# The subln scale of a fused attention-and-FFN kernel: one inverse root in place of an inverse root and a product

## The chip, the cores and the metric

The kernel runs on one core of one Trainium2 chip. The metric is the device time of one execution in microseconds (us); times between two runs of one kernel are medians. The engines are called by the names of the profile: PE is TensorE's matmul, PEld its weight load, DVE is VectorE, ACT is ScalarE, POOL is GpSimd, SP is SyncE (its queue, SPq, issues most transfers).

## What is computed

The input x has 8 batches of 256 tokens by 512 channels. A time-mixing recurrence (wkv) over the tokens is added to x, and then a gated FFN with ternary weights and 8-bit activations. The change lies in the FFN:

```python
gate = bit_linear(x, w_gate)
up = bit_linear(x, w_up)
activated = up * jnp.square(jax.nn.relu(gate))
activated = subln(activated, subln_weight)
return bit_linear(activated, w_down)

def subln(x, g):
    var = jnp.mean(jnp.square(x), axis=-1, keepdims=True)
    return x * jax.lax.rsqrt(var + LN_EPS) * g
```

`bit_linear` quantises each token's row to 8 bits by its largest absolute value, and each weight matrix to -1, 0, 1 by its mean absolute value. The kernel multiplies the integers and brings in the scales afterwards. So the activated rows that it holds lack a factor for each token: kappa, which is the cube of the row's input scale times a constant of the two weight matrices. The true row is kappa times the held one.

## The kernel before

A batch is two tiles of 128 tokens (s = 0, 1); a tile of batch b is written (b, s). I is 2048, the width of the FFN, and is worked through in four chunks of 512. The program of each engine is written out by hand, call by call, in an order that is fixed when the kernel is built; the engines meet at semaphores. There is no planner. A loop over batches 1 to 5 stands in the middle of each engine's program, with batch 0 ahead of it (interleaved with the weights, which are summed, rounded and made ternary by all of DVE, ACT and POOL) and the last two batches behind it.

The way of one tile through the FFN:

- `gate_up` (PE, lines 405 and 413): two times four matmuls a chunk. ACT takes relu and square of the gate, DVE multiplies with up (`act_chunk`, line 923), POOL multiplies with the subln weights (`act_g_chunk`, line 1312).
- ACT sums the squares of the row into `sumsq` (`sum_squares`, line 646), DVE takes the row's largest absolute value after `act_g_chunk` (`abs_max`, line 928).
- `kappa` (POOL, lines 1277 to 1290) works on both tiles of a batch at once: 128 x 2 numbers. It reads `mx2`, which DVE wrote in `ln2_scale_max` (line 900), and the constant `c_gu` of the weights.
- `rstd3` (POOL, lines 1319 to 1330) works on one number a token. From `sumsq` and kappa squared it makes the scale `rho` of the row.
- DVE works out the quantising scale from `rho` and the maximum (`q_max`, `q_recip`, `q_set`, lines 981 to 992), POOL quantises the row (`quant`, line 1348), PE transposes it (`turn_q`, line 431), ACT copies it out of PSUM, and PE multiplies with w_down (`down`, line 445). DVE adds the result to the residual stream (`final`, line 1001), with a scale `osc` that POOL makes (`final_scale`, line 1339).

What the next batch needs runs beside it: `divide` (POOL, line 1294) ends the recurrence of a batch, PE transposes its result (`turn_y`, line 375) and DVE adds it to x (`residual`, line 884); `rstd1` and `rstd2` (POOL, lines 1249 to 1262) are the inverse roots of two layer norms.

`mx2` has one buffer. DVE may write it for batch b + 1 once `kappa` of batch b has read it for the last time; `ln2_scale_max` therefore waits for a count of `kappa_step`, a semaphore that each step of `kappa` raises by one.

## Time and profile before

| | |
|---|---|
| median of 3 runs | 262.36 us (262.31 to 262.39) |
| the profiled execution, its own time | 262.24 us |
| its span in the trace | 260.4 us, 4104 instructions |
| busy: PE | 210.1 us, 81% |
| busy: DVE | 226.6 us, 87% |
| busy: ACT | 234.3 us, 90% |
| busy: POOL | 209.3 us, 80% |

The span is what the trace covers; the execution's own time is 1.84 us longer. Starts below are counted from the start of the span. A share of busy time is an average over stages: weights and batch 0 until about 80 us, the loop until about 208 us, then the last two batches. An entry "[1.81 <-POOL ...]" behind an instruction is the idle time of its engine just before it, and what ended it.

### The profile page before, as it was taken

Reading aid. Unit: us, or ns where it says so; the run is one execution under the profiler, and the core shown is the slowest. Engines: PE = TensorE matmul, PEld = TensorE weight load, DVE = VectorE, ACT = ScalarE, POOL = GpSimd, SP = SyncE. Lnnn points to the kernel's source line nnn. Section 1 sums busy time; section 2 is a strip of 40 time slices with the busy share of each in tenths; the row PEclk is TensorE's granted clock in tenths of the full one; section 3 lists DMA queues with packets and bytes.
Section 4 is the critical chain, followed back from the end, with each engine's and each line's share of the span. In section 5 each row is a group of like instructions: output and inputs, shape, how many; then the busy total and the mean of one; then the engine's idle time right before and its main releaser. Section 6 shows DMA issues by size and latency. Waiting matters only on the chain.

```text
span 260.4 us, 4104 instructions
## 1 busy us (share of the span) xinstructions
PE 210.1 (81%) x1238; PEld 112.2 (43%) x1238; DVE 226.6 (87%) x376; ACT 234.3 (90%) x378; POOL 209.3 (80%) x281
## 2 busy tenths in 40 slices
PE   0112326596599989998999899989998999999985
PEld 0111212242245544554455445544654445444544
DVE  5888989999999999999999999999988866595681
ACT  5589999999999999999999999999999989798930
POOL 1305999989999988998899889989987899989720
PEclk9999999979999999999999999999999999999999
DMA  6999999240003012301140204010101010100112
GB/s 226 393 387 377 387 387 399 87 165 26 0 0 89 35 44 78 105 20 63 60 122 0 87 37 122 3 40 0 43 0 42 0 44 1 40 3 0 40 43 81
DMA packets 15637, 26.54 MB, mean 102 GB/s; under 512 B 896, under 2 KB 5376, under 8 KB 15488
## 3 DMA queue, kind: packets, MB, share of 16 engines
q1 hardware_dynamic: 15328, 26.22, 28.5%
q8 instruction: 10, 0.16, 0.3%
q10 hardware_dynamic: 288, 0.07, 0.1%
q14 instruction: 11, 0.09, 0.1%
HBM read 22.09 MB, written 4.19 MB: 101 GB/s over the span
## 4 chain that ended last, share of the span: by engine, by line
PE 64%; POOL 17%; DMA 5%; issue 4%; SPq 3%; DVE 3%; ACT 2%; POOLq 0%; DVEq 0%
PE ps_out L445 18%; PE ps_gu L405 18%; PE ps_gu L413 17%; PE ps_turn_q L431 5%; DMA v_in<-ctx_v 5%; POOL stage_b L1312 4%; POOL wu L1362 3%; SPq L288 3%; PE ps_y L375 2%; POOL ratio L1294 2%; PE ps_wkv L366 2%; POOL stage_b L1354 2%; POOL wg L1362 1%; ACT xq_t L610 1%; PE ps_turn_q L392 1%
## 5 line engine op out<-in xcount | busy, mean ns | idle before, releaser
L1312 POOL TENSOR_TENSOR stage_b<-stage_b,subln_b 128x512 f32<-128x512 f32 x63 | 80.1, 1290 | 0.6
L405 PE MATMUL ps_gu<-wg,xq_t 128*128 128x512 bf16 x256 | 67.4, 387 | 5.6 <-DVE stage_b L923 4.2
L413 PE MATMUL ps_gu<-wu,xq_t 128*128 128x512 bf16 x256 | 67.2, 386 | 1.3 <-POOL wu L1362 1.1
L445 PE MATMUL ps_out<-wd,stage_q 128*128 128x512 f16 x240 | 54.3, 379 | 0.4 <-DVE out_sb L1001 0.4
L923 DVE TENSOR_TENSOR stage_b<-ps_gu,relu_sq 128x512 f32<-128x512 f32 x64 | 43.6, 683 | 9.7 <-ACT relu_sq L642 7.5
L638 ACT ACTIVATE relu_sq<-ps_gu 128x512 f32<-128x512 f32 x64 | 37.8, 593 | 3.7 <-PE ps_gu L405 3.6
L642 ACT ACTIVATE relu_sq<-relu_sq 128x512 f32<-128x512 f32 x63 | 39.3, 628 | 0.6
L413 PEld LDWEIGHTS ps_gu<-wu,xq_t 128*128 128x128 bf16 x256 | 25.3, 100 | 33.2 <-issue 2.2
L928 DVE TENSOR_REDUCE am<-stage_b 128x1 f32<-128x2048 f32 x15 | 34.1, 2274 | 3.4 <-POOL stage_b L1312 3.4
L864 DVE TENSOR_TENSOR_SCAN hist<-decay_row,ps_wkv 128x1024 f32<-128x1024 f32 x16 | 36.5, 2279 | 0.2
L620 ACT ACTIVATE stage_q<-ps_turn_q 128x1024 f16<-128x1024 f16 x31 | 31.7, 1021 | 5.4 <-PE ps_turn_q L431 4.5
L405 PEld LDWEIGHTS ps_gu<-wg,xq_t 128*128 128x128 bf16 x256 | 23.1, 99 | 28.6 <-DVE stage_b L923 4.8
L445 PEld LDWEIGHTS ps_out<-wd,stage_q 128*128 128x128 f16 x240 | 23.2, 98 | 28.2 <-DVE out_sb L1001 0.6
L1348 POOL TENSOR_SCALAR stage_q<-stage_b,s 128x2048 f16<-128x2048 f32 x15 | 29.6, 1972 | 2.9 <-DVE s L992 1.7
L646 ACT ACTIVATE trash<-stage_b 128x2048 bf16<-128x2048 f32 x15 | 28.7, 1911 | 0.8 <-DVE stage_b L923 0.8
L366 PE MATMUL ps_wkv<-ident,e_tok 128*128 128x128 f32 x64 | 11.6, 312 | 15.1 <-ACT e_tok L583 10.4
L431 PE MATMUL ps_turn_q<-ident,stage_q 128*128 128x128 f16 x248 | 18.9, 219 | 5.8 <-ACT xq_t L610 3.9
L875 DVE SCALAR_TENSOR_TENSOR ratio<-ps_wkv,bonus,hist 128x512 f32<-128x512 f32 x32 | 22.5, 744 | 0.1
L431 PEld LDWEIGHTS ps_turn_q<-ident,stage_q 128*128 128x128 f16 x248 | 15.8, 98 | 12.0 <-issue 5.9
L1294 POOL TENSOR_TENSOR ratio<-ratio 128x1024 f32<-128x1024 f32 x8 | 18.9, 2363 | 1.0 <-ACT ratio L630 1.0
L366 PEld LDWEIGHTS ps_wkv<-ident,e_tok 128*128 128x128 f32 x64 | 9.1, 163 | 17.9 <-issue 9.6
L1001 DVE SCALAR_TENSOR_TENSOR out_sb<-ps_out,osc,x 128x512 f32<-128x512 f32 x15 | 11.2, 750 | 4.3 <-PE ps_out L445 3.4
(111 smaller groups left out, 345.3 us busy)
## 6 DMA issues: line engine op xcount, KB each, us to landing
x_in<-x SPq DMA_DIRECT2D x8, 512.0 KB, 3.7
v_in<-ctx_v SPq DMA_DIRECT2D x8, 512.0 KB, 4.5
stage_a<-w_gate_t SPq DMA_DIRECT2D x4, 1024.0 KB, 11.9
stage_b<-w_up_t SPq DMA_DIRECT2D x4, 1024.0 KB, 14.1
out<-out_sb SPq DMA_DIRECT2D x15, 256.0 KB, 2.1
stage_q<-w_down_t SPq DMA_DIRECT2D x2, 1024.0 KB, 14.4
stage_a<-w_down_t SPq DMA_DIRECT2D x2, 1024.0 KB, 9.0
subln_b<-subln SPq DMA_DIRECT2D x1, 1024.0 KB, 12.4
```

What stands on the lines that cost most here:

```text
L405: last = pe.matmul(gate_bank(g)[:, :], xq_t[:, b.parity, k, s * P:(s + 1) * P], wg[:, k, j * CH:(j + 1) * CH], start=(k == 0), stop=(k == ...
L413: last = pe.matmul(up_bank(g)[:, :], xq_t[:, b.parity, k, s * P:(s + 1) * P], wu[:, k, j * CH:(j + 1) * CH], start=(k == 0), stop=(k == KT ...
L431: last = pe.transpose(ps_q[:, i, :], q16[:, s, m * P:(m + 1) * P], ident16[:, :])
L445: last = pe.matmul(ps_out[:, :], q_t[:, s, m, :], wd[:, m, :], start=(m == 0), stop=(m == IT - 1))
L620: sc.activation(q_t[:, s, h * IT // 2:(h + 1) * IT // 2, :], ps_q[:, :, :], ACT.Copy, bias=-ROUND16)\
L638: sc.activation(relu_sq[:, j % 2, :], gate_bank(g)[:, :], ACT.Relu).then_inc(relu_done, 1)
L642: sc.activation(relu_sq[:, j % 2, :], relu_sq[:, j % 2, :], ACT.Square).then_inc(square_done[j], 1)
L864: ve.tensor_tensor_scan(hist[:, half, 1:], decay_row[:, half, :, :, :].rearrange("p i k t -> p (i k t)"), ps_wkv[:, :, :].rearrange("p i c ...
L923: ve.tensor_tensor(act[:, s, j * CH:(j + 1) * CH], up_bank(g)[:, :], relu_sq[:, j % 2, :], ALU.mult).then_inc(act_done, 1)
L928: ve.tensor_reduce(am3[:, s:s + 1], act_g[:, s, :], AX_X, ALU.max, apply_absolute_value=True)\
L1312: pool.tensor_tensor(act_g[:, s, c], act[:, s, c], subln_b[:, c], ALU.mult).then_inc(act_g_done, 1)
L1348: pool.tensor_scalar(q16[:, s, :], act_g[:, s, :], s2[:, s:s + 1], ROUND16, ALU.mult, ALU.add)\
```

## The change

With S = sumsq and K = kappa, rho was K / sqrt(K * K * S / I + eps). It is now 1 / sqrt(S / I + eps / K^2), the same number, scaled throughout by a power of two (`RHO_SCALE`), which the quantising steps take out again. kappa itself is no longer made. In its place `kappa` makes eps / K^2 at once: K is a constant times the cube of `mx2`, so eps / K^2 is the power -6 of `mx2` times a constant `c_m`, which needs a cube root of `c_gu`, once.

- `kappa`: a multiplication with `c_m` and a minimum, then a power: two steps a batch, where there were four. For batch 0 two more steps stand ahead of them: the cube root of `c_gu` (a power of 128 x 1) and its product with a constant.
- `rstd3`: a multiply-add with the tile of eps / K^2, then the power -0.5, whose result is rho: two steps a tile, where there were three.
- Two more memsets at the start of POOL's program, for the exponents 1/3 and -6.
- `ln2_scale_max` waits for the first of kappa's two steps, as before for the second of four.

```diff
+RHO_SCALE = 2.0 ** 30
+M_MAX = 1e5
...
 def ln2_scale_max(b, s):
-                    ve.wait_ge(kappa_step, 4 * b.n - 2)
+                    ve.wait_ge(kappa_step, 2 * b.n - 1)
...
 def q_max(b, s):
-                ve.tensor_scalar(mb[:, c], am3[:, c], rho[:, c], CLIP_EPS, ALU.mult, ALU.max)\
+                ve.tensor_scalar(mb[:, c], am3[:, c], rho[:, c], CLIP_EPS * RHO_SCALE, ALU.mult, ALU.max)\
...
 def kappa(b):
                 for s in range(SL):
                     pool.wait_ge(ln2_step[s], 5 * b.n + 3)
-                pool.tensor_tensor(kap_part[:, :], mx2[:, :], mx2[:, :], ALU.mult).then_inc(kappa_step, 1)
-                pool.wait_ge(kappa_step, 4 * b.n + 1)
-                pool.tensor_tensor(kap_cube[:, :], kap_part[:, :], mx2[:, :], ALU.mult).then_inc(kappa_step, 1)
                 if b.n == 0:
                     pool.wait_ge(gu_scale_step, 2)
-                pool.wait_ge(kappa_step, 4 * b.n + 2)
-                pool.tensor_scalar(kap[:, b.parity, :], kap_cube[:, :], c_gu[:, 0:1], 1.0, ALU.mult, ALU.mult)\
-                    .then_inc(kappa_step, 1)
-                pool.wait_ge(kappa_step, 4 * b.n + 3)
-                pool.tensor_tensor(kap2[:, b.parity, :], kap[:, b.parity, :], kap[:, b.parity, :], ALU.mult)\
-                    .then_inc(kappa_step, 1)
+                    pool.tensor_tensor(c_root[:, :], c_gu[:, :], third_power[:, :], ALU.pow).then_inc(c_m_step, 1)
+                    pool.wait_ge(c_m_step, 1)
+                    pool.tensor_scalar(c_m[:, :], c_root[:, :], (RHO_SCALE * SUBLN_EPS ** -0.5) ** (1.0 / 3.0), 1.0,
+                                       ALU.mult, ALU.mult).then_inc(c_m_step, 1)
+                    pool.wait_ge(c_m_step, 2)
+                pool.tensor_scalar(m6[:, :], mx2[:, :], c_m[:, 0:1], M_MAX, ALU.mult, ALU.min).then_inc(kappa_step, 1)
+                pool.wait_ge(kappa_step, 2 * b.n + 1)
+                pool.tensor_tensor(eps3[:, b.parity, :], m6[:, :], neg_six[:, :], ALU.pow).then_inc(kappa_step, 1)
...
 def rstd3(b, s):
                 c = slice(s, s + 1)
-                pool.wait_ge(kappa_step, 4 * b.n + 4)
+                pool.wait_ge(kappa_step, 2 * b.n + 2)
                 pool.wait_ge(sumsq_done, SL * b.n + s + 1)
-                pool.tensor_scalar(ve3[:, c], sumsq[:, c], kap2[:, b.parity, c], SUBLN_EPS * I, ALU.mult, ALU.add)\
-                    .then_inc(var_done, 1)
+                pool.tensor_scalar(ve3[:, c], sumsq[:, c], 1.0 / (I * RHO_SCALE ** 2), eps3[:, b.parity, c],
+                                   ALU.mult, ALU.add).then_inc(var_done, 1)
                 pool.wait_ge(var_done, SL * b.n + s + 1)
-                pool.tensor_tensor(r3[:, c], ve3[:, c], neg_half[:, 0:1], ALU.pow).then_inc(rstd_done, 1)
-                pool.wait_ge(rstd_done, SL * b.n + s + 1)
-                pool.tensor_scalar(rho[:, c], r3[:, c], kap[:, b.parity, c], float(I) ** 0.5, ALU.mult, ALU.mult)\
-                    .then_inc(rho_done, 1)
+                pool.tensor_tensor(rho[:, c], ve3[:, c], neg_half[:, 0:1], ALU.pow).then_inc(rho_done, 1)
...
             pool.memset(neg_half[:, :], -0.5).then_inc(halves_set, 1)
+            pool.memset(third_power[:, :], 1.0 / 3.0).then_inc(halves_set, 1)
+            pool.memset(neg_six[:, :], -6.0).then_inc(halves_set, 1)
```

The rows below are GpSimd's program from `kappa` of batch 0 to the first instruction behind `rstd3` of tile (0, 0). Ahead of it stands the inverse root of tile (1, 0), behind it the rounding of a part of w_down. Names are cut of their numbers (ve, r and mx are ve3, r3 and mx2). Before:

```order
L1280 TENSOR_TENSOR kap_part<-mx 128x2
L1282 TENSOR_TENSOR kap_cube<-kap_part,mx 128x2
L1286 TENSOR_SCALAR kap<-kap_cube,c_gu 128x2
L1289 TENSOR_TENSOR kap<-kap 128x2
L1249 TENSOR_SCALAR ve<-mv 128x2
L1251 TENSOR_TENSOR r<-ve,neg_half 128x2
L1253 TENSOR_TENSOR nb<-mv,r 128x2
L1255 TENSOR_SCALAR nb<-nb 128x2
L1312 TENSOR_TENSOR stage_b<-stage_b,subln_b 128x512 x3
L1324 TENSOR_SCALAR ve<-sumsq,kap 128x1
L1327 TENSOR_TENSOR r<-ve,neg_half 128x1
L1329 TENSOR_SCALAR rho<-r,kap 128x1
```

With the change, on the same engine, in the same stretch:

```order
L1285 TENSOR_TENSOR c_root<-c_gu,third_power 128x1
L1287 TENSOR_SCALAR c_m<-c_root 128x1
L1290 TENSOR_SCALAR m<-mx,c_m 128x2
L1292 TENSOR_TENSOR eps<-m,neg_six 128x2
L1252 TENSOR_SCALAR ve<-mv 128x2
L1254 TENSOR_TENSOR r<-ve,neg_half 128x2
L1256 TENSOR_TENSOR nb<-mv,r 128x2
L1258 TENSOR_SCALAR nb<-nb 128x2
L1314 TENSOR_TENSOR stage_b<-stage_b,subln_b 128x512 x3
L1326 TENSOR_SCALAR ve<-sumsq,eps 128x1
L1329 TENSOR_TENSOR rho<-ve,neg_half 128x1
L1353 TENSOR_SCALAR stage_a<-stage_a,w_inv 128x2048
```

In batch 0, four small instructions stand where four stood, two of them powers; `rstd3` is one shorter. In `kappa` of every other batch the first two of the four are missing. No other instruction has changed its place on any engine.

## Rows read from the trace of the kernel before

**Rows 1.** Busy time by stage: stretch, its length, PE, PEld, DVE, ACT, POOL; clock, DMA.

```profile
55.00:82.00 27.00, 21.56 (x122) 10.68 (x121) 26.34 (x41) 26.68 (x41) 24.94 (x35) 1.00 0.06 20
82.00:208.00 126.00, 122.11 (x748) 65.82 (x746) 119.94 (x201) 122.10 (x211) 113.32 (x160) 1.00 0.16 51
```

**Rows 2.** List of waits, 82 to 208 us: total us, times, longest.

```profile
PE ps_turn_q L431 <- ACT xq_t L610: 3.9, 5, 0.8
```

**Rows 3.** Chain that ended last, in order of time, 49 to 83 us.

```profile
78.73 2.33 POOL ratio L1294
...
81.37 0.66 PE ps_y L375 x4
```

**Rows 4.** Timeline, TensorE, 70 to 82 us: start, duration, instruction.

```profile
70.97 0.62 PE L431 MATMUL ps_turn_q<-ident,stage_q 128*128 128x128 f16 x8 [1.81 <-POOL stage_q L1348]
...
81.37 0.42 PEld L375 LDWEIGHTS ps_y<-ident,ratio 128*128 128x128 f32 x4 [0.32 <-POOL ratio L1297]
```

**Rows 5.** Timeline, the last tile's scale, 248 to 251 us.

```profile
248.17 0.26 POOL L1329 TENSOR_SCALAR rho<-r,kap 128x1 f32<-128x1 f32 x1
...
250.34 0.21 DVE L981 TENSOR_SCALAR mb<-am,rho 128x1 f32<-128x1 f32 x1
```

**Rows 6.** Instructions on the tile ve: ns least/median/most, first and last start.

```profile
L1327 POOL TENSOR_TENSOR r<-ve,neg_half x16: 537/547/548, 63.7 to 247.5; 128x1 f32<-128x1 f32 x16
...
L1251 POOL TENSOR_TENSOR r<-ve,neg_half x8: 702/706/1517, 6.3 to 169.4; 128x2 f32<-128x2 f32 x8
```

**Rows 7.** Instructions on the tile kap, same columns.

```profile
L1329 POOL TENSOR_SCALAR rho<-r,kap x16: 264/264/267, 64.4 to 248.2; 128x1 f32<-128x1 f32 x16
L1286 POOL TENSOR_SCALAR kap<-kap_cube,c_gu x8: 266/266/1334, 56.4 to 231.8; 128x2 f32<-128x2 f32 x8
```

**Rows 8.** Timeline, GpSimd, 55 to 65 us.

```profile
55.72 0.19 POOL L1280 TENSOR_TENSOR kap_part<-mx 128x2 f32<-128x2 f32 x1
...
56.36 1.33 POOL L1286 TENSOR_SCALAR kap<-kap_cube,c_gu 128x2 f32<-128x2 f32 x1 [0.18 <-POOL kap_cube L1282]
...
58.06 0.19 POOL L1249 TENSOR_SCALAR ve<-mv 128x2 f32<-128x2 f32 x1
...
59.67 3.73 POOL L1312 TENSOR_TENSOR stage_b<-stage_b,subln_b 128x512 f32<-128x512 f32 x3
...
64.38 0.27 POOL L1329 TENSOR_SCALAR rho<-r,kap 128x1 f32<-128x1 f32 x1
64.73 1.98 POOL L1354 TENSOR_SCALAR stage_a<-stage_a,w_inv 128x2048 f32<-128x2048 f32 x1
```

**Rows 9.** Timeline, VectorE, 56 to 75 us.

```profile
56.28 1.28 DVE L1032 TENSOR_SCALAR stage_q<-stage_q,w_inv 128x2048 f32<-128x2048 f32 x1
...
59.20 0.21 DVE L900 TENSOR_SCALAR mx<-am,r 128x1 f32<-128x1 f32 x1
...
64.33 2.27 DVE L928 TENSOR_REDUCE am<-stage_b 128x1 f32<-128x2048 f32 x1
...
72.31 2.27 DVE L1025 TENSOR_SCALAR wd<-stage_a 128x2048 f16<-128x2048 f32 x1
...
74.61 0.69 DVE L1027 TENSOR_SCALAR wd<-wd 128x2048 f16<-128x2048 f16 x1
```

**Rows 10.** Timeline, GpSimd, 71 to 79 us.

```profile
71.00 2.50 POOL L1312 TENSOR_TENSOR stage_b<-stage_b,subln_b 128x512 f32<-128x512 f32 x2
...
74.67 0.68 POOL L1280 TENSOR_TENSOR kap_part<-mx 128x2 f32<-128x2 f32 x1
...
76.22 1.27 POOL L1312 TENSOR_TENSOR stage_b<-stage_b,subln_b 128x512 f32<-128x512 f32 x1
...
78.47 0.26 POOL L1329 TENSOR_SCALAR rho<-r,kap 128x1 f32<-128x1 f32 x1
78.69 2.37 POOL L1294 TENSOR_TENSOR ratio<-ratio 128x1024 f32<-128x1024 f32 x1
```

More of the change, by code:

```diff
@@ L103, in build @@
         neg_half = sb("neg_half", [P, 2])
+        third_power = sb("third_power", [P, 1])
+        neg_six = sb("neg_six", [P, 2])
+        c_root = sb("c_root", [P, 1])
+        c_m = sb("c_m", [P, 1])
         neg_round = sb("neg_round", [P, 1])
@@ L135, in build @@
         s1 = sb("s1", [P, SL])
-        kap_part = sb("kap_part", [P, SL])
-        kap_cube = sb("kap_cube", [P, SL])
-        kap = sb("kap", [P, 2, SL])
-        kap2 = sb("kap2", [P, 2, SL])
+        m6 = sb("m6", [P, SL])
+        eps3 = sb("eps3", [P, 2, SL])
         sumsq = sb("sumsq", [P, 2])
         ve3 = sb("ve3", [P, 2])
-        r3 = sb("r3", [P, 2])
         am3 = sb("am3", [P, 2])
@@ L184, in build @@
         gu_scale_step = sem("gu_scale_step")
+        c_m_step = sem("c_m_step")
         out_scale_set = sem("out_scale_set")
@@ L220, in build @@
         var_done = sem("var_done")
-        rstd_done = sem("rstd_done")
         rho_done = sem("rho_done")
@@ L1045, in out_scale @@
                 ve.wait_ge(w_scale, 9)
-                ve.tensor_scalar(c_out[:, :], w_mean[:, 2:3], tanh_g[:, 1:2], 1.0 / 127.0, ALU.mult, ALU.mult)\
+                ve.tensor_scalar(c_out[:, :], w_mean[:, 2:3], tanh_g[:, 1:2], 1.0 / (127.0 * RHO_SCALE), ALU.mult, ALU.mult)\
                     .then_inc(out_scale_set, 1)
@@ L1368, in _ @@
             pool.memset(neg_round[:, :], -ROUND).then_inc(consts_set, 1)
-            pool.wait_ge(halves_set, 1)
+            pool.wait_ge(halves_set, 3)
             narrow_ident()
```

## The prediction

> **What bounds the kernel now.** I read the stages first, then the waits in the long middle, then the chain that ended last, and only then the instructions that the diff touches.
>
> The stages show two regimes. From 82 to 208 us TensorE is busy for 122.11 of 126 us, and from 55 to 82 us for only 21.56 of 27 [rows 1]. In the middle the one wait of TensorE on another engine that is listed is for ScalarE's copy of the turned activations: 3.9 us in 5 times [rows 2]. It is a latency that TensorE starts itself by its own transposes; GpSimd does not stand in it. So between 82 and 208 us a shorter GpSimd program is worth nothing. The chain says where the regimes meet: it runs through GpSimd up to divide(2) at 78.73, then steps over to TensorE's transposes of y at 81.37 and stays there, apart from TensorE's own round trips [rows 3]. What moves the start of those transposes moves the end. There are two places in the stage before where TensorE waits for GpSimd: 1.81 us at 70.97 for the first quantised tile, and 0.32 us at 81.37, before the weight load, for divide(2) [rows 4]. At the end of the kernel the last rho starts at 248.17 and its reader, q_max, at 250.34, where it stands behind VectorE's last maximum [rows 5]: the shorter chain of the last tile has some 1.9 us of cover, so it is worth nothing there.
>
> The change is therefore priced on GpSimd between 55.7 and 81.4 us, where it has next to no idle time.
>
> **Prices.** A power of one column takes 547 ns, of two columns 706 (median) [rows 6]. Both were measured with the exponent -0.5. A step with a scale from a tile takes 264 to 266 ns; one of them, kap of batch 0, took 1334 [rows 7]. From the end of one such step to the start of the next pass 0.09 us (64.38 plus 0.26, next at 64.73) [rows 8]. The powers with exponents 1/3 and -6 are not in the trace. Bounds: below, a step with no power at all, 264 ns; above, twice the power, 1.09 and 1.41 us, an estimate by doubling the rows. I take 547 and 706, as operation, engine and sizes are the same and the 16 powers of rstd3 on different data lie between 537 and 548 [rows 6].
>
> **kappa of batch 0** is dearer. Before: from 55.72 to the next instruction at 58.06, 2.34 us [rows 8]. After: c_root from 55.72 to 56.27; c_m then starts at 56.36, exactly where kap stood [rows 8]. That is the bad spot: VectorE's weight rounding runs from 56.28 for 1.28 us, to 57.56 [rows 9], and kap, which needed 266 ns elsewhere, ended at 57.69. I give c_m the same end. Then m6 (57.78 to 58.05) and eps3 (58.14 to 58.84), and the next instruction at 58.93: **+0.87 us**. Two added memsets at the very start lie in a wait for a transfer; I cost them at nothing.
>
> What is queued behind on GpSimd: the rstd1 of batch 3, then the three act_g chunks, which start at 60.54 in place of 59.67 and end at 64.27 in place of 63.40 [rows 8]. VectorE wants their result for abs_max at 64.33 [rows 9]: the cover shrinks from 0.93 to 0.06 us but holds. The other waiter is ln2_scale_max of batch 1, at 59.20 on VectorE [rows 9]. It now waits for the first counted step of kappa, m6, which ends at 58.05: 1.15 us of cover.
>
> **rstd3 of tile (0,0)** loses its third step: from 64.38 to 64.73, **-0.35 us** [rows 8]. So the weight rounding, act_g and quant(0,0) behind it come 0.52 us late, and TensorE's transposes go from 70.97 to 71.49: GpSimd ends that wait [rows 4], so all of it is passed on.
>
> **kappa of batch 1**: before, 74.67 to 76.22, with the first step held up until about 75.35 by a VectorE instruction on w_down [rows 9, 10]. After, m6 meets the same and the power of 706 ns with its gap stands in place of three steps that took 0.87: within 0.1 us of nothing; I take **0**.
>
> **rstd3 of tile (0,1)**: between 0.22 us (78.47 to 78.69, where divide starts as rho ends [rows 10]) and the 0.35 above; I take **-0.30**.
>
> **The sum.** divide(2) comes 0.87 - 0.35 + 0 - 0.30 = 0.22 us late. TensorE's own queue, 0.52 late since 71.49, has used up the 0.32 that it waited there, and stands 0.20 late. The later one decides: **+0.22 us** at 81.37. The other six calls of kappa and fourteen of rstd3 give GpSimd time that the TensorE queue does not take up. The profiled execution took 262.24 us for a span of 260.4, so by this 262.46. The median of the runs is 262.36, 0.12 above it; I put the forecast on the median: 262.36 + 0.22, about **262.6 us**. A measurement of this kernel tells some 0.2%, 0.52 us, from no change, so the forecast is "the same", on the slow side.
>
> **A rule beside it.** Two act_g chunks start at 71.00 and end at 73.50 [rows 10]. VectorE's step on w_down starts at 72.31 and takes 2.27 us [rows 9], against 1.28 for the rounding of as many elements. Read as a wait for the second chunk, which began some 0.06 us ahead of it, its own work is 1.08 us. With GpSimd 0.52 us later, the second chunk would begin at 72.77, after that step has been asked for. If the step then goes first, the chunk runs from 73.85 to 75.10, VectorE's next step on w_down (0.69 us [rows 9]) holds osc up to about 75.9, m6 ends at 76.2 and eps3 at 77.0, and the last act_g chunk comes some 0.75 in place of 0.52 us late: divide(2) at +0.45, the time **262.8 us**. The Trainium skill (SBUF — State Buffer, section "Who interferes with whom") says that a two-port VectorE instruction and a GpSimd one exclude each other for a whole instruction, and that the order of issue decides. The trace agrees where kap took 1334 ns beside the rounding; by that rule the order here turns round.
>
> **Rivals.**
>
> *Dear powers: slower.* The place is the two eps3 steps and c_root; the price is unmeasured. For: a power costs about twice a plain step [rows 6, 7], so it is worked out in more than one pass, and an exponent of -6 or 1/3 may need more of that than -0.5. Against: 537 to 548 ns on all data. At double, c_root ends at 56.81, inside VectorE's rounding, so c_m ends as before; eps3 makes it +1.57 us; rstd3 gives back 0.35, kappa of batch 1 adds 0.70, rstd3 gives back 0.30: +1.62, **264.0 us**; the chunks would end at 64.97 and hold VectorE's abs_max too. It decides once the two eps3 together cost 0.3 us more than I took (0.22 + 0.3 passes 0.52).
>
> *GpSimd is the bound after all: faster.* If each of the 16 tiles passed its 0.35 us to the end, 5.6 us less the 0.87: **257.6 us**. For: GpSimd's chain leads to 78.73 us [rows 3], and its chunks feed VectorE's maximum. Against: TensorE's stage from 82 us, and the list of its waits. A small form of it: powers near the lower bound, so that kappa costs what it did and only the two rstd3 count: -0.35 at 70.97, **262.0 us**, still no measurable change.
>
> *Port order turned round*, as above: 262.8 us.
>
> *The change does not shorten rstd3*: excluded, since the instruction list shows two steps.
>
> **How the numbers follow.** Forecast 0.47, port order 0.20, cheap powers 0.08: these are "the same", 0.75. Dear powers 0.15, and 0.03 for a delay of VectorE where the cover of 0.06 us fails and the stage goes over 0.5: slower 0.18. GpSimd as the bound 0.02, and 0.05 for turns at the port that fall better than before: faster 0.07. The range goes from the cheap powers, 262.0, to powers of two columns some 60% dearer, 263.4; it leaves out the upper half of the dear case and the large gain.
>
> **What would show it.** c_root near 0.55 and eps3 near 0.71 us, with c_m held up to about 57.7; rstd1 of batch 3 starting near 58.9; the transposes of the first quantised tile near 71.5 and those of y near 81.6; TensorE's busy time in the middle unchanged, and GpSimd's busy time 2 to 4 us lower, as sixteen third steps of 0.264 us go and nine powers take the place of plain steps. It is wrong if eps3 takes over 0.9 us, if TensorE stops at a place where it did not wait for GpSimd, or if the transposes of y come before 81.2.

## The result and the profile after

The changed kernel takes 262.80 us (median of 13 runs, 262.33 to 264.03) against 262.21 us of the kernel before (13 runs, 261.44 to 262.39): a ratio of 1.0034, 95% interval 1.0025 to 1.0043. (The medians alone give 1.0023; in the ratio the upper group below counts for more.) It is slower by 0.59 us, a little more than the 0.52 that the prediction called telling. The time lies inside the range that was forecast, but on the side that had only 0.18.

The runs of the changed kernel fall in two groups: nine at 262.33 to 262.88 us and four at 263.62 to 264.03. The profiled execution is one of the lower group: 262.61 us for a span of 260.8. The stages [rows 1] now read:

```profile
55.00:82.00 27.00, 22.67 (x118) 10.98 (x117) 26.06 (x41) 26.64 (x42) 25.29 (x31) 0.94 0.06 20
82.00:208.00 126.00, 122.05 (x746) 65.69 (x745) 119.93 (x202) 122.23 (x211) 111.64 (x140) 1.00 0.16 51
```

Between 82 and 208 us GpSimd works 1.68 us less, TensorE's time stays, and the list of waits shows where the saved time goes: GpSimd waits more for others. Its wait for VectorE's quantising scale, 1.2 us in one time before, is now 3.8 us in 6. TensorE's wait [rows 2] is what it was, 3.9 us in 5 times.

```profile
POOL stage_q L1347 <- DVE s L995: 3.8, 6, 1.7
```

GpSimd's timeline from 55 to 66 us, the place of kappa(0) and of the first rstd3 [rows 8]:

```profile
55.75 0.55 POOL L1285 TENSOR_TENSOR c_root<-c_gu,third_power 128x1 f32<-128x1 f32 x1
56.39 0.19 POOL L1287 TENSOR_SCALAR c_m<-c_root 128x1 f32<-128x1 f32 x1
56.68 1.29 POOL L1290 TENSOR_SCALAR m<-mx,c_m 128x2 f32<-128x2 f32 x1
58.05 0.71 POOL L1292 TENSOR_TENSOR eps<-m,neg_six 128x2 f32<-128x2 f32 x1
58.85 0.19 POOL L1252 TENSOR_SCALAR ve<-mv 128x2 f32<-128x2 f32 x1
...
64.18 0.27 POOL L1326 TENSOR_SCALAR ve<-sumsq,eps 128x1 f32<-128x1 f32 x1
...
65.07 1.98 POOL L1353 TENSOR_SCALAR stage_a<-stage_a,w_inv 128x2048 f32<-128x2048 f32 x1
```

The instruction behind kappa(0) starts at 58.85 in place of 58.06: +0.79. rstd3(0,0) takes 0.89 us from the end of the chunks to the next start (64.18 to 65.07) where it took 1.33 (63.40 to 64.73): -0.44. Over the whole run the powers cost what the rows of before said (least/median/most, in ns):

```profile
L1290 POOL TENSOR_SCALAR m<-mx,c_m x8: 307/308/1291, 56.7 to 231.3; 128x2 f32<-128x2 f32 x8
L1292 POOL TENSOR_TENSOR eps<-m,neg_six x8: 707/708/714, 58.1 to 231.7; 128x2 f32<-128x2 f32 x8
```

GpSimd's second kappa and rstd3 [rows 10]:

```profile
75.04 0.79 POOL L1290 TENSOR_SCALAR m<-mx,c_m 128x2 f32<-128x2 f32 x1
...
76.59 1.28 POOL L1314 TENSOR_TENSOR stage_b<-stage_b,subln_b 128x512 f32<-128x512 f32 x1
...
78.71 2.37 POOL L1296 TENSOR_TENSOR ratio<-ratio 128x1024 f32<-128x1024 f32 x1
```

divide(2) starts at 78.71 where it started at 78.69: the delay of GpSimd is gone there. But the delay of the run is not. VectorE had already been started late, by the act_g chunk that ends at 77.87, and from there it runs without a wait up to act_chunk(1,0,3). VectorE's timeline, of before and then of after:

```profile
77.53 2.29 DVE L928 TENSOR_REDUCE am<-stage_b 128x1 f32<-128x2048 f32 x1 [0.19 <-POOL stage_b L1312]
...
82.93 0.69 DVE L923 TENSOR_TENSOR stage_b<-ps_gu,relu_sq 128x512 f32<-128x512 f32 x1
...
85.73 0.67 DVE L923 TENSOR_TENSOR stage_b<-ps_gu,relu_sq 128x512 f32<-128x512 f32 x1
```

```profile
77.90 2.29 DVE L931 TENSOR_REDUCE am<-stage_b 128x1 f32<-128x2048 f32 x1 [0.20 <-POOL stage_b L1314]
...
83.30 0.68 DVE L926 TENSOR_TENSOR stage_b<-ps_gu,relu_sq 128x512 f32<-128x512 f32 x1
...
86.10 0.66 DVE L926 TENSOR_TENSOR stage_b<-ps_gu,relu_sq 128x512 f32<-128x512 f32 x1
```

The same eight microseconds on TensorE, of before and then of after (matmuls alone):

```profile
82.08 1.03 PE L405 MATMUL ps_gu<-wg,xq_t 128*128 128x512 bf16 x4
82.95 1.03 PE L413 MATMUL ps_gu<-wu,xq_t 128*128 128x512 bf16 x4
83.81 1.03 PE L405 MATMUL ps_gu<-wg,xq_t 128*128 128x512 bf16 x4
...
90.36 3.62 PE L445 MATMUL ps_out<-wd,stage_q 128*128 128x512 f16 x16
```

```profile
82.18 1.04 PE L408 MATMUL ps_gu<-wg,xq_t 128*128 128x512 bf16 x4
83.05 1.03 PE L416 MATMUL ps_gu<-wu,xq_t 128*128 128x512 bf16 x4
84.13 1.02 PE L408 MATMUL ps_gu<-wg,xq_t 128*128 128x512 bf16 x4
...
90.73 3.62 PE L448 MATMUL ps_out<-wd,stage_q 128*128 128x512 f16 x16
```

The weight load ahead of the third of these groups, of before and then of after. The trace puts its wait down to "issue", to nothing that it shows, and not to VectorE; that it is VectorE is shown by e11 and e12 below.

```profile
83.73 0.61 PEld L405 LDWEIGHTS ps_gu<-wg,xq_t 128*128 128x128 bf16 x4 [0.25 <-issue]
```

```profile
84.10 0.56 PEld L408 LDWEIGHTS ps_gu<-wg,xq_t 128*128 128x128 bf16 x4 [0.52 <-issue]
```

The chain that ended last has the late step in it too, without its cause. It steps from GpSimd to TensorE at 71.33 now, where it did so at 81.37 [rows 3]; the wait at 84 us is in it as 0.06 us of "issue" and bears no name of VectorE.

```profile
69.30 1.99 POOL stage_q L1347
...
71.33 0.62 PE ps_turn_q L434 x8
...
84.08 0.06 issue
```

In before a group of gate matmuls follows the group of up matmuls 0.86 us after its start (82.95 to 83.81): TensorE is back to back, and the act_chunk that it needs ended at 83.62, just in time. After, the step is 1.08 us (83.05 to 84.13), because that act_chunk ended at 83.98. So at 82 us TensorE is 0.10 late, at 84 it is 0.32 late, and at down (90.36 against 90.73) 0.37. That 0.37 stays to the end: the profiled executions differ by 262.61 - 262.24 = 0.37. The last rho starts at 247.9 and its reader at 250.7, so the shorter chain of the last tile is worth nothing there, as forecast [rows 5].

### The profile page after: what moved, and what is told of

It reads as the page before. It is cut to its first block, busy times and chain, and to the rows that moved or that the text cites. A ratio compares the mean times of both kernels' runs of the same rounds, so it can differ in the third digit from the quotient of the medians.

```text
span 260.8 us, 4075 instructions
## 1 busy us (share of the span) xinstructions
PE 212.5 (81%) x1238; PEld 112.8 (43%) x1238; DVE 226.8 (87%) x376; ACT 234.2 (90%) x378; POOL 207.7 (80%) x253
## 4 chain that ended last, share of the span: by engine, by line
PE 68%; POOL 17%; ACT 4%; DMA 4%; issue 4%; DVE 1%; SPq 1%; POOLq 0%; DVEq 0%
PE ps_out L448 20%; PE ps_gu L408 19%; PE ps_gu L416 18%; PE ps_turn_q L434 6%; DMA stage_a<-w_gate_t 4%; POOL wu L1361 3%; POOL stage_a L1353 2%; POOL stage_b L1314 2%; PE ps_y L378 2%; POOL ratio L1296 2%; PE ps_wkv L369 2%; ACT wg L661 2%; POOL stage_b L1353 2%; POOL wg L1361 1%; ACT xq_t L613 1%
## 5 line engine op out<-in xcount | busy, mean ns | idle before, releaser
L408 PE MATMUL ps_gu<-wg,xq_t 128*128 128x512 bf16 x256 | 68.8, 393 | 4.1 <-DVE stage_b L926 2.7
```

Source lines behind the costliest of these rows:

```text
L408: last = pe.matmul(gate_bank(g)[:, :], xq_t[:, b.parity, k, s * P:(s + 1) * P], wg[:, k, j * CH:(j + 1) * CH], start=(k == 0), stop=(k == ...
```

## The experiments

Two theories stood after the result. **VectorE's run:** abs_max(0,1) starts when GpSimd's act_g chunk ends, and from there VectorE's uninterrupted work sets when TensorE can go on; the delay of kappa(0) reaches the end that way. **The prediction's path:** TensorE's own queue, late since its transposes at 71 us, or divide(2), sets it. Beside them stood the upper group of runs, which neither explains.

One table holds what the traces gave: the start of abs_max(0,1) on VectorE, of the gate matmuls behind the transposes of y and of the `down` matmuls behind them on TensorE, and the two distances to `down`. "Median" is that of the timed executions of that row; the other columns come from the profiled one. e6, e7 and e8 are single executions.

| kernel | median us | abs_max(0,1) | gate | down | from abs_max | from gate |
|---|---|---|---|---|---|---|
| before | 262.21 | 77.53 | 82.08 | 90.36 | 12.83 | 8.28 |
| changed | 262.80 | 77.90 | 82.18 | 90.73 | 12.83 | 8.55 |
| e1 changed, again | 262.71 | 77.93 | 82.20 | 90.75 | 12.82 | 8.55 |
| e2 root ahead | 262.14 | 77.35 | 81.62 | 90.18 | 12.83 | 8.56 |
| e3 short rstd3 | 261.96 | 77.00 | 81.80 | 90.08 | 13.08 | 8.28 |
| e4 two more steps | 263.58 | 78.25 | 82.83 | 91.08 | 12.83 | 8.25 |
| e5 no root | 263.48 | 78.95 | 83.24 | 91.78 | 12.83 | 8.54 |
| e6, e7 changed, one execution each | 263.61, 263.72 | 77.70, 77.79 | 83.48, 83.57 | 91.72, 91.82 | 14.02, 14.03 | 8.24, 8.25 |
| e8 two more steps, one execution | 263.34 | 78.60 | 83.18 | 91.43 | 12.83 | 8.25 |
| e9 no root, one operand | 261.88 | 77.06 | 81.90 | 90.17 | 13.11 | 8.27 |
| e10 VectorE late | 262.61 | 77.45 | 82.23 | 90.62 | 13.17 | 8.39 |
| e11 times_v later | 262.88 | 77.74 | 82.02 | 90.80 | 13.06 | 8.78 |
| e12 times_v cut | 262.26 | 77.60 | 81.88 | 90.12 | 12.52 | 8.24 |

12.83 us is the distance where VectorE's run sets it: in the changed kernel 8.86 us from abs_max(0,1) to the end of act_chunk(1,0,3) at 86.76, and TensorE's work behind that. 8.24 to 8.28 us is TensorE's work without a gap. The later of the two decides, and in the kernel before they end together.

**e1: the changed kernel again.** No edit.

> The changed kernel once more, word for word. My theory (only GpSimd's stretch from 55.7 to 81.4 us counts, the two added steps of batch 0 cost about 0.8 us there, each shorter rstd3 gives back 0.35) expects 262.6 us in most executions, with c_root 0.55, eps3 0.71, the first quantised tile's transposes near 71.3 to 71.5 us. It has nothing for the group of executions near 263.8. The rival on the clock expects that some executions lie about 1.1 us higher, and that such a one shows the granted clock at its lower level in a stretch after 71 us, where TensorE is the last to be ready; the rival on the port expects in such a one the step on w_down ahead of the second act_g chunk, and divide(2) some 0.45 us late.

262.71 us (11 runs, 262.44 to 263.97), ratio 1.0031 (1.0017 to 1.0046). Seven runs lie at 262.44 to 262.84 and four at 263.72 to 263.97, so the two groups are the kernel's own. GpSimd's timeline shows the detail that the prediction had expected and the first profile had not:

```profile
56.33 1.27 POOL L1287 TENSOR_SCALAR c_m<-c_root 128x1 f32<-128x1 f32 x1
...
58.09 0.71 POOL L1292 TENSOR_TENSOR eps<-m,neg_six 128x2 f32<-128x2 f32 x1
```

Here c_m stands behind VectorE's rounding, in the first profile m6 did. The end of kappa differs by 0.03 us.

**e2: the root and its scale taken out of kappa(0)**, to the place ahead of GpSimd's ln2_center(1,0).

```diff
+            def cube_root():
+                pool.wait_ge(gu_scale_step, 2)
+                pool.tensor_tensor(c_root[:, :], c_gu[:, :], third_power[:, :], ALU.pow).then_inc(c_m_step, 1)
...
             def kappa(b):
-                    pool.tensor_tensor(c_root[:, :], c_gu[:, :], third_power[:, :], ALU.pow).then_inc(c_m_step, 1)
...
+            cube_root()
             ln2_center(Batch(1), 0)
```

> The changed kernel with the cube root and c_m made ahead, just before GpSimd's centring of tile (1,0), where it waits 0.64 us for VectorE. My theory: the two steps take 0.83 us, of which 0.64 less the queue gap lies in that wait, some 0.4 us is left; kappa of batch 0 then costs what it did in the kernel before (within 0.1 us). First quantised tile's transposes near 71.0 to 71.1, time 262.3 to 262.4. Rival, that the dearer part is elsewhere (two steps of kappa with a power): 262.6 as the changed kernel.

262.14 us (12 runs, 261.84 to 262.85), ratio 0.9997 (0.9988 to 1.0005), no upper group. The size of the gain was underrated. Of the 0.83 us from 51.25 some 0.25 are left, as GpSimd's next step, z, starts at 52.19 where it started at 51.94 in before; the rest lies in a wait for VectorE. But kappa(0) came out shorter than in before, 1.95 us (55.99 to 57.94) against 2.34, as its first step was done before VectorE's rounding began at 56.54.

```profile
51.25 0.55 POOL L1281 TENSOR_TENSOR c_root<-c_gu,third_power 128x1 f32<-128x1 f32 x1
...
56.38 1.47 POOL L1294 TENSOR_TENSOR eps<-m,neg_six 128x2 f32<-128x2 f32 x1
```

So the slowdown comes from the two steps that stood ahead in kappa(0): moved, they leave no slowdown. The table adds that TensorE reached its gate matmuls 0.46 us earlier than before, and `down` only 0.18 earlier: 0.28 us went in VectorE's run again, whose 12.83 us had started just 0.18 earlier.

**e3: before, with rstd3 shortened alone** (its third step left out, so that rho lacks the factor kappa).

```diff
-                pool.tensor_tensor(r3[:, c], ve3[:, c], neg_half[:, 0:1], ALU.pow).then_inc(rstd_done, 1)
-                pool.wait_ge(rstd_done, SL * b.n + s + 1)
-                pool.tensor_scalar(rho[:, c], r3[:, c], kap[:, b.parity, c], float(I) ** 0.5, ALU.mult, ALU.mult)\
-                    .then_inc(rho_done, 1)
+                pool.tensor_tensor(rho[:, c], ve3[:, c], neg_half[:, 0:1], ALU.pow).then_inc(rho_done, 1)
```

> The kernel before, with nothing changed but the third step of rstd3 left out (the product with kappa; the output lacks that factor). My theory: -0.35 us at the first quantised tile, TensorE's transposes at 70.6, and -0.3 more on divide(2), so TensorE gains 0.35: 261.9 us against 262.2 of the kernel before. If GpSimd were the bound behind 82 us, the fourteen other tiles would give up to 4.9 us more: 257. If TensorE's start at 71 us did not matter: 262.2.

261.96 us (11 runs, 261.59 to 262.28), ratio 0.9991 (0.9983 to 1.0000): the time is as expected. This is what the useful half of the change is worth, of sixteen steps that leave GpSimd: 0.26 us by the medians (262.22 of before, timed beside it). The 0.28 us at `down` can't be read so, as this execution was 0.29 us early at kappa(0) already (55.43 against 55.72). The next limit shows in the trace: divide(2) now waits for ScalarE, and the transposes of y behind it. ScalarE was late because it had waited 0.57 us, up to 64.81, for gate matmuls of TensorE that ran at the lower clock (the granted clock from 64 to 67 us is 0.54 here, and 1.00 in before, where ScalarE has no such wait).

```profile
78.41 2.37 POOL L1294 TENSOR_TENSOR ratio<-ratio 128x1024 f32<-128x1024 f32 x1 [0.57 <-ACT ratio L630]
```

**e4: before, with two steps more ahead of kappa(0)**, the root and a scale that nobody reads.

```diff
+                if b.n == 0:
+                    pool.wait_ge(gu_scale_step, 2)
+                    pool.tensor_tensor(c_root[:, :], c_gu[:, :], third_power[:, :], ALU.pow).then_inc(c_m_step, 1)
+                    pool.wait_ge(c_m_step, 1)
+                    pool.tensor_scalar(c_m[:, :], c_root[:, :], 1024.0, 1.0, ALU.mult, ALU.mult).then_inc(c_m_step, 1)
+                    pool.wait_ge(c_m_step, 2)
```

> The kernel before, with the two steps (cube root and its product) added ahead of kappa of batch 0 and not used. My theory: +0.8 us on GpSimd from 58 us on, the first quantised tile's transposes at 71.7 to 71.8, divide(2) +0.8: TensorE +0.8 at the transposes of y: 263.0 us against 262.2. Rival, that the cost of the change comes from the clock in single executions: 262.2 to 262.5 in most, with a group some 1.1 us higher.

263.58 us (6 runs: three at 263.07 to 263.17, three at 263.98 to 264.44), ratio 1.0055 (1.0036 to 1.0074); the profiled execution took 263.07. In it the order at the place that GpSimd and VectorE share turned round, as the prediction's rival had it. VectorE's step on w_down, which in the first profile of the changed kernel took 2.15 us behind the second act_g chunk, went first, and the chunks on GpSimd became the slow ones (2.50 us in that profile):

```profile
72.70 1.42 DVE L1029 TENSOR_SCALAR wd<-stage_a 128x2048 f16<-128x2048 f32 x1
74.15 1.65 DVE L1031 TENSOR_SCALAR wd<-wd 128x2048 f16<-128x2048 f16 x1
```

```profile
71.76 3.49 POOL L1322 TENSOR_TENSOR stage_b<-stage_b,subln_b 128x512 f32<-128x512 f32 x2
```

abs_max(0,1) is 0.72 late and `down` is 0.72 late. The turned order itself costs nothing by then: from the start of the two chunks to the end of the third pass 6.46 us (71.76 to 78.22), and 6.49 in before (71.00 to 77.49), as the steps between them are no longer held up. The rule of the Trainium skill that the prediction set beside the trace (SBUF — State Buffer, "Who interferes with whom": the order of issue decides who blocks) agrees with the 2.15 and 1.42 us of these two orders. The changed kernel has the first order in its two lower-group profiles (2.15 and 2.31 us) and the second in e6 and e7. For eps3 in e2 the order of issue did not decide, as the last section shows. e8, one more execution of e4, took 263.34 us:

> The kernel before with the two added steps, one look. Lower group 263.1 us, with VectorE's abs_max of tile (0,1) 0.7 us late; in the upper group (264.0 to 264.4) the same two readings as for the changed kernel.

It shows the same 12.83 us from a start at 78.60, and no fall of the clock at 72 us; the upper group of e4 was not caught in a trace.

**e5: no root at all.** GpSimd raises `mx2` to the power -6 and multiplies with a constant that VectorE makes once.

```diff
+                ve.reciprocal(c_root[:, :], c_gu[:, :]).then_inc(c_m_step, 1)
+                ve.wait_ge(c_m_step, 1)
+                ve.tensor_tensor(c_m[:, :], c_root[:, :], c_root[:, :], ALU.mult).then_inc(c_m_step, 1)
...
-                pool.tensor_scalar(m6[:, :], mx2[:, :], c_m[:, 0:1], M_MAX, ALU.mult, ALU.min).then_inc(kappa_step, 1)
-                pool.tensor_tensor(eps3[:, b.parity, :], m6[:, :], neg_six[:, :], ALU.pow).then_inc(kappa_step, 1)
+                pool.tensor_tensor(m6[:, :], mx2[:, :], neg_six[:, :], ALU.pow).then_inc(kappa_step, 1)
+                pool.tensor_scalar(eps3[:, b.parity, :], m6[:, :], c_m[:, 0:1], 1.0, ALU.mult, ALU.mult)\
```

> The changed kernel without the cube root: GpSimd takes the power -6 of the maximum itself, and multiplies with a constant that VectorE makes ahead by two small steps, in a wait of 0.5 us. kappa of batch 0 is then two steps, the first of them a power that overlaps VectorE's rounding. The theory as it stands after the first four runs (the end moves with the start of VectorE's abs_max of tile (0,1), which waits for GpSimd's last act_g chunk, and with the first quantised tile): kappa of batch 0 as in the kernel before within 0.1 us, the first quantised tile 0.4 to 0.5 us earlier (70.5), TensorE 0.2 to 0.3 ahead behind 82 us, as in the run with the short rstd3: 261.9 to 262.0 us against 262.2, and no executions near 263.8. If two steps a batch with a power cost more than four plain ones in the loop: 262.6.

A miss: 263.48 us (5 runs, 263.21 to 263.83), ratio 1.0045 (1.0032 to 1.0059). The tiny step on VectorE, 128 numbers, took 1.75 us, and ended when GpSimd's step that began at 49.45 ended:

```profile
49.60 1.75 DVE L1048 TENSOR_TENSOR c_m<-c_root 128x1 f32<-128x1 f32 x1
```

```profile
49.45 1.89 POOL L1362 TENSOR_SCALAR wu<-stage_b 128x2048 bf16<-128x2048 int16 x1
```

The sum w_tot behind it started at 51.28 where the changed kernel has it at 49.96, and what follows came 1.1 to 1.3 us later (kappa(0) at 57.01 in place of 55.75, the first quantised tile's transposes at 72.42 in place of 71.33).

**e9: the same with a square that reads one tensor.**

```diff
-                ve.tensor_tensor(c_m[:, :], c_root[:, :], c_root[:, :], ALU.mult).then_inc(c_m_step, 1)
+                ve.tensor_scalar(c_m[:, :], c_root[:, :], c_root[:, 0:1], 1.0, ALU.mult, ALU.mult).then_inc(c_m_step, 1)
```

> As the version without a cube root, with one difference: VectorE's square of the reciprocal takes its second factor as a scale from the tile and reads one tensor. Theory (that version lost its time only because the form with two tensors stood 1.75 us behind GpSimd's ternary step at 49.5 us): the square takes about 0.2 us, the sum w_tot is back at 49.96, the weight rounding at 56.5, and the rest is as in the run where rstd3 lost its third step: down at 90.36 us of before comes 0.3 to 0.4 us earlier, time 261.8 to 262.0, no runs above 263. Rival (any step of VectorE there is held up by GpSimd, or the power of mx2 in place of a product is what cost the time): w_tot near 51.3 again and 263.4 us.

261.88 us (12 runs, 261.37 to 262.25), ratio 0.9987 (0.9978 to 0.9995), no upper group. It is a little faster than the kernel before, with the lowest median here: what the change could have been.

```profile
49.77 0.21 DVE L1048 TENSOR_SCALAR c_m<-c_root 128x1 f32<-128x1 f32 x1
```

The form of this one instruction is worth 1.6 us (263.48 to 261.88; before, timed beside each, took 262.18 and 262.17). The Trainium skill (SBUF — State Buffer, "Who interferes with whom") says that a VectorE instruction with two inputs in SBUF contends with a GpSimd one that reads SBUF, and that one with at most one such input, outside the two-port modes, does not; the 1.75 and 0.21 us agree. `down` came 0.19 earlier than before, not the 0.3 to 0.4 expected; as in e3, divide(2) waits for ScalarE (0.59 us), which had waited 0.77 us for TensorE at the lower clock.

**e10: before, with VectorE alone made late**, by a multiply of 128x512 behind q_set(0,1).

```diff
                 q_set(prev, 1)
+                if n == 1:
+                    ve.tensor_scalar(pad[:, :], subln_b[:, 0:CH], 1.0, None, ALU.mult)
                 act_chunk(b, 0, 1)
```

> The kernel before with one step of VectorE more that nobody reads (a multiply of 128x512), behind q_set of tile (0,1) and ahead of act_chunk(1,0,1). By the weight rounding (1.28 us for four times the elements) it takes an estimated 0.3 to 0.4 us. GpSimd and the scale of quant(0,1) don't see it. Theory (VectorE's chain from abs_max(0,1) to act_chunk(1,0,2) sets when TensorE goes on at 83.8 us): the transposes of y stay at 81.37 with their wait of 0.32 us, the gate matmuls at 83.81 come 0.3 to 0.4 us later, and so does every landmark behind; time 262.5 to 262.6. Rival (the path runs through GpSimd's divide and TensorE's own queue, VectorE has room there): nothing moves, 262.2.

262.61 us (11 runs, 262.31 to 262.94) against 262.17 of before, ratio 1.0013 (1.0005 to 1.0022). From abs_max(0,1) to `down` there are now 13.17 us, 0.34 more, which is what the added step takes until the next one starts (80.99 to 81.33). The path of GpSimd was not quite left alone: its copy behind divide(2) took 0.41 us in place of 0.19 beside the added step, and the transposes of y came 0.15 late (81.52), where they should have stood. Between gate and `down` 0.11 us were added, and `down` is 0.26 late. So the run of VectorE is shown, if not cleanly.

**e11: the changed kernel with a step of VectorE moved**, times_v(3,0) behind act_chunk(1,0,2).

```diff
                 act_chunk(b, 0, 1)
-                times_v(third, 0)
+                if n > 1:
+                    times_v(third, 0)
                 residual(nxt, 0)
                 act_chunk(b, 0, 2)
+                if n == 1:
+                    times_v(third, 0)
```

> The changed kernel with VectorE's times_v(3,0) (0.69 us) moved behind act_chunk(1,0,2). Theory (VectorE's chain is what passes the delay on): TensorE's wait of 0.52 us at 84.1 goes, gate matmuls at 83.6 to 83.8 in place of 84.13, down at 90.36 of before within -0.25 to +0.05 in place of +0.37; the lower group of runs at 262.0 to 262.3 in place of 262.3 to 262.9. The runs above 263.5, which come from the granted clock at 72 us, stay, as nothing changes ahead of 81 us. Rival (TensorE's own lateness since 71.3 us is passed on): 84.1 and 262.6 as before the move.

262.88 us (10 runs: eight at 262.69 to 263.03, two at 264.33 and 264.40), ratio 1.0042 (1.0025 to 1.0059). A miss of the time, and of half the theory: the gap at 84.13 went, as TensorE by itself was not late, but the moved step came in front of the scan, and the next act_chunk was awaited in its place.

```profile
83.75 1.03 PE L408 MATMUL ps_gu<-wg,xq_t 128*128 128x512 bf16 x4
...
86.89 1.04 PE L408 MATMUL ps_gu<-wg,xq_t 128*128 128x512 bf16 x3 [0.36 <-DVE stage_b L926]
```

A step that is moved within a run without a wait does not shorten the run.

**e12: the changed kernel with that step cut** from 512 columns to 4.

```diff
+                n = 4 if b.n == 3 and half == 0 else 2 * T
-                ve.tensor_tensor(ps_ev[:, :], ps_exp[:, :], v_in[:, b.parity, half * 2 * T:(half + 1) * 2 * T],
+                ve.tensor_tensor(ps_ev[:, 0:n], ps_exp[:, 0:n], v_in[:, b.parity, half * 2 * T:half * 2 * T + n],
```

> The changed kernel with VectorE's times_v(3,0) cut from 512 columns to 4; the output leaves out the factor v of the other columns in that half of batch 3. Nothing is moved, so VectorE's run from abs_max(0,1) to act_chunk(1,0,3) is some 0.5 us shorter with GpSimd and TensorE as they were. Theory (that run of VectorE holds TensorE; TensorE by itself is 0.11 late, 82.18 against 82.08): no wait for VectorE at 84.1 nor at 86.8, gate matmuls at 83.9, 86.5 and down at 90.4 to 90.5 (+0.05 to +0.15 to before); most runs at 262.2 to 262.4, and about a quarter near 263.4, as the granted clock at 72 us is not touched. Rival (TensorE's lateness since 71.3 us goes on by itself, or through ScalarE): 84.1, 86.8, 90.7, and 262.6 as it was.

262.26 us (11 runs: nine at 261.61 to 262.44, two at 263.58 and 263.67) against 262.03 of before, ratio 1.0016 (1.0000 to 1.0033). GpSimd and TensorE do what they did, VectorE's run is 0.5 us shorter, and TensorE goes from gate to `down` without a gap:

```profile
81.88 1.04 PE L408 MATMUL ps_gu<-wg,xq_t 128*128 128x512 bf16 x4
...
90.12 3.62 PE L448 MATMUL ps_out<-wd,stage_q 128*128 128x512 f16 x16
```

8.24 us, and the lower group is nearly back at the time of before: the median of its nine runs is 262.17, 0.14 above, where that of the changed kernel is 0.44 above (262.65 against 262.21). This execution was some 0.3 us earlier at 71 us than that of the changed kernel (71.03 against 71.33), so its landmarks are compared by distance and not by place. The prediction's path is refuted as the whole: of the 0.37 us, 0.10 are TensorE's own and 0.27 are waits for VectorE (8.55 - 8.28). The two runs of the upper group are still there, so they have another cause. The same cut in the kernel before was not run; there TensorE has no gap between gate and `down` that it could close.

**e6 and e7: the upper group.** Two single executions of the changed kernel.

> The changed kernel, one look. If it falls into the upper group (near 263.8 us): the rival on the clock expects the granted clock at its lower level in a stretch behind 71 us that the lower group's traces do not show, and TensorE late by about 1.1 us from there on; the rival on the port expects the step on w_down ahead of the second act_g chunk and VectorE's abs_max of tile (0,1) late by some 0.4 us more. In the lower group: 262.6 us, as the two traces there are.

> As the look before: the changed kernel once more, with the same two readings of the upper group.

Both fell in it: 263.61 and 263.72 us. The view by stretches, PEclk being the first number behind the five engines, of the lower-group profile and then of e6:

```profile
64.00:67.00 3.00, 3.00 (x10) 1.33 (x8) 3.00 (x4) 2.67 (x7) 2.92 (x4) 0.50 0.00 0
...
72.50:75.50 3.00, 3.00 (x22) 1.56 (x20) 2.97 (x3) 3.00 (x5) 3.00 (x4) 1.00 0.00 0
```

```profile
64.00:67.00 3.00, 1.61 (x12) 0.99 (x12) 3.00 (x5) 3.00 (x7) 2.83 (x5) 1.00 0.00 0
...
72.50:75.50 3.00, 3.00 (x14) 1.61 (x13) 2.96 (x3) 2.90 (x5) 3.00 (x3) 0.50 0.00 0
```

TensorE's granted clock falls to the lower of its two levels (0.50, 1.2 GHz) in either, but at another place. (All of before, changed and e6 have a low stretch between 50 and 55 us besides.) In the lower-group profile it is low at 64 to 67 us, where TensorE had just waited 2.04 us for VectorE, and where the kernel before still had 1.32 us of waiting right behind (at 67.27); in front of the first quantised tile it waits 1.77 us as it is, so the low clock is not passed on by TensorE there; only ScalarE and VectorE come later by it, as in e3. In e6 and e7 it is low at 72.5 to 75.5, right behind that wait for the first quantised tile, which was 2.26 us long here:

```profile
71.17 0.62 PE L434 MATMUL ps_turn_q<-ident,stage_q 128*128 128x128 f16 x8 [2.26 <-POOL stage_q L1347]
...
72.70 1.91 PE L416 MATMUL ps_gu<-wu,xq_t 128*128 128x512 bf16 x4
...
77.20 2.11 PE L448 MATMUL ps_out<-wd,stage_q 128*128 128x512 f16 x9
```

Four matmuls take 1.91 us in place of 1.03, `down` of (0,0) comes at 77.20 in place of 75.87, and here TensorE has nothing to wait for behind it that would hide this: `down` at 90.36 of before is 1.36 and 1.46 late, a microsecond more than in the lower group.

The order at the place that GpSimd and VectorE share has turned round in both as well, which the lower group's profiles do not have. Of e6:

```profile
71.20 3.48 POOL L1314 TENSOR_TENSOR stage_b<-stage_b,subln_b 128x512 f32<-128x512 f32 x2
```

```profile
72.06 1.50 DVE L1028 TENSOR_SCALAR wd<-stage_a 128x2048 f16<-128x2048 f32 x1
```

VectorE reaches this step at 72.06, against 72.78 in the lower group's profile, and so ahead of GpSimd's second chunk. It is not what costs the microsecond: the third chunk ends 6.46 us after the start of the first (6.51 in the lower group), abs_max(0,1) starts 22.15 us after kappa(0) in both (55.55 to 77.70, and 55.75 to 77.90), and e4 and e8 have the same order without the fall at 72 us and follow abs_max(0,1) by the usual 12.83 us.

Of 24 timed runs of the changed kernel eight lie in the upper group, of 92 of the kernel before none (the highest is 262.82), of e2, e3, e9 and e10 none of 46 (the highest is 262.94). In four of the fourteen traces the clock is full from 61 to 70 us; the waits of TensorE for the first quantised tile are 1.81 (before), 1.20 (e5), 2.26 (e6) and 2.27 us (e7) there, and it fell behind the two longer ones. What decides in one execution where the clock falls stays open; the runs only show that the changed kernel reaches the place where it costs, and that versions with a shorter kappa(0) did not. For the runs without a trace the clock is inferred from their times.

## Why the prediction was right in its prices and short in its path

- **Prices, right.** c_root 0.55 us (taken: 0.547), eps3 0.708 (0.706); dear powers fall. m6 took 0.308 and not 0.265, too little to matter.
- **kappa(0), right.** +0.79 for +0.87 in the first profile; in e1 the end is 0.03 later. c_m was held to 57.60 in e1; in the first profile it slipped through, and m6 behind it was held to 57.97. Two places for one wait, the same end.
- **rstd3(0,0), a little more than taken.** -0.44 for -0.35, as the gap between the second and third step goes as well. So TensorE's transposes come at 71.33, +0.36 for +0.52.
- **kappa(1) and rstd3(0,1), right.** 1.55 us from the start of kappa(1) to the act_g chunk both times (0, as taken), and -0.36 for -0.30. divide(2) stands at +0.02 for +0.22.
- **The cover of abs_max(0,0), right.** It was to shrink to 0.06 us and hold. In e1 the chunks end at 64.22 and abs_max(0,0) starts at 64.25 without a wait. In the first profile it starts at 64.73, but there the chunks were done at 64.18: VectorE was itself late, by 0.24 us at its rounding already (56.52 against 56.28). e1 lacks that and has abs_max(0,1) at 77.93 all the same, so it was not the path.
- **The step that failed is the sum: "What moves the start of those transposes moves the end."** By it TensorE would use up its 0.32 us of waiting at 81.37 and go on 0.20 late (it was 0.10). It missed a third way. The act_g chunk that ends at 77.87 comes 0.37 late, releases VectorE's abs_max(0,1) 0.37 late, and VectorE's run of 12.83 us to `down` has no wait in which to lose it. The row with [0.19 <-POOL stage_b] on VectorE at 77.53 was in the trace of before; I had asked on which engine TensorE waits, and there it waited for nobody, because the two runs ended together. +0.37 in place of +0.22. One of the signs that I had named for being wrong, TensorE stopping at a place where it did not wait for GpSimd, came true at 84.13.
- **The upper group was not foreseen.** A third of the runs cost a further microsecond by the clock, and put the median at +0.59 and the ratio at 1.0034, where the lower group's median lies 0.44 above before and the two profiled executions differ by 0.37.
- **Luck in the number.** GpSimd's delay at the first quantised tile was taken too large (0.52 for 0.36), the path by VectorE was left out, and the forecast stood on 262.36, where the median of before in the result is 262.21. These partly cancel, and so 262.65, the lower group, lies at the 262.6 of the forecast. That 262.80 is the time of the port rival is chance: it is a median over two groups.
- **The rivals.** Port order turned round: it did, in e6 and e7 of the changed kernel and in e4 and e8, but not at its price of 0.23 us more. I had let the later steps keep their waits; osc and m6 lose theirs (0.69 and 0.30 us in e6, 1.24 and 0.79 in the lower group), and divide(2) starts 22.98 us after kappa(0) in e6 (55.55 to 78.53), against 22.96 in the lower group (55.75 to 78.71). GpSimd as the bound: refuted, since e3 takes sixteen steps away and gains 0.26 us (262.22 to 261.96). TensorE's middle is unchanged (122.05 of 126 us), and GpSimd's busy time fell by 1.6 us (209.3 to 207.7), not 2 to 4. Sixteen third steps give back 4.2; each kappa, at 0.308 + 0.708 us, is dearer than the four plain steps that it replaces (about 0.85), and kappa(0) has 0.74 us of steps more, some 2.1 together. That leaves 2.1; the other half microsecond is not traced.

## What to carry to other kernels

A delay leaves an engine by every instruction that waits for it, and where two paths end together the one in which no wait is shown can be the one that passes it on: measure the distance between two landmarks on each engine, and see which one stays constant. A step saved sixteen times, almost always off the path, was worth 0.26 us, and two steps of setup on the path cost more; setup belongs where its engine waits anyway (e2), or on an engine with room (e9). When a step on one engine can come before or after one on another, price what the turned order frees behind it too (e4, e6). When a kernel's runs fall in groups, look at the granted clock by stretches in one run of each before explaining the median.

## What the hardware showed that was not expected

- Where nothing holds it up, a power on 128x2 numbers costs 0.70 to 0.71 us for the exponents -0.5 and -6 alike, and one on 128x1 0.55 for -0.5 and 1/3.
- A step of VectorE on 128 numbers took 1.75 us with two tensor inputs and 0.21 with one, beside the same step of GpSimd (e5, e9).
- A power on GpSimd can be held up after it has begun: in e2 eps3 started at 56.38, 0.16 us ahead of VectorE's rounding, and took 1.47 us in place of 0.71, while the rounding took its usual 1.28. So for this pair the order of issue did not decide, as it had between the chunks and w_down in e4; the trace of before has another such power (29.31, 1.52 us, beside a rounding at 29.51).
- The fall of the granted clock to 0.50 moved between executions of one program from 64 us to 72.5 us, and cost a microsecond at the later place. At the earlier one it cost the changed kernel nothing that shows, but it held up divide(2) by way of ScalarE in e3 and e9.
